# A two-layer network: the first layer's norms and SBUF products divided anew among VectorE, ScalarE and GpSimd

**Profile.** How to read it: one execution, slowest core, us unless ns; L and a number is a source line. 1 busy time by engine, 2 the same in 40 slices (tenths; PEclk the granted TensorE clock), 3 DMA queues, 4 the chain that set the end, 5 groups by cost and what they waited for, 6 DMA issues and landing times. The chain is left out here.

```text
span 2119.8 us, 35850 instructions
## 1 busy us (share of the span) xinstructions
PE 1829.8 (86%) x12301; PEld 1580.2 (75%) x12301; DVE 1392.0 (66%) x3120; ACT 1226.7 (58%) x1937; POOL 1111.6 (52%) x1027
## 2 busy tenths in 40 slices
PE   7977768988898989987778998799589999977998
PEld 7865657777777777776557887688489999966887
DVE  2479897796877877978988435333277777534333
ACT  3576667776776676766764544144166666542342
POOL 3057665564554555555777604365445555532564
PEclk9999889999998999998998999899789999978999
DMA  3032222112212122121221405111345535151113
GB/s 107 11 106 79 74 69 66 60 58 65 65 62 70 54 58 65 54 68 61 73 88 55 135 15 30 16 46 42 112 134 151 138 113 161 36 31 14 37 47 100
DMA packets 125275, 149.60 MB, mean 71 GB/s; under 512 B 14317, under 2 KB 69674, under 8 KB 125098
## 3 DMA queue, kind: packets, MB, share of 16 engines
q1 hardware_dynamic: 117930, 136.78, 24.0%
q0 software_dynamic: 7168, 10.53, 1.7%
HBM read 115.97 MB, written 31.29 MB: 69 GB/s over the span
## 5 line engine op out<-in xcount | busy, mean ns | idle before, releaser
L719 POOL TENSOR_TENSOR db<-du_m,bt 128x512 f32<-128x512 f32 x256 | 327.8, 1281 | 497.0 <-DVE bank L724 361.1
L750 POOL TENSOR_TENSOR y_m<-y_m,ph 128x512 f32<-128x512 f32 x240 | 323.4, 1349 | 0.0
L724 DVE TENSOR_TENSOR_SCAN bank<-bank,db 128x512 f32<-128x512 f32 x256 | 312.1, 1219 | 7.5 <-ACT bank L709 7.5
L709 ACT ACTIVATE bank<-dt_m,a_neg 128x512 f32<-128x512 f32 x256 | 176.6, 690 | 99.1 <-DVE ph L739 92.6
L739 DVE TENSOR_TENSOR ph<-bank,ct 128x512 f32<-128x512 f32 x240 | 165.8, 691 | 8.2
L1044 POOL TENSOR_TENSOR s_a<-s_a,mx_a 128x768 f32<-128x768 f32 x64 | 94.5, 1477 | 100.6 <-DVE mx_a L1245 100.6
L1276 PE MATMUL bank<-vb_a,pT_a 96*128 96x64 f32 x1024 | 121.5, 272 | 0.2 <-DVE o_a L1287 0.2
L1276 PEld LDWEIGHTS bank<-vb_a,pT_a 96*128 96x128 f32 x1024 | 119.4, 192 | 0.3 <-DVE o_a L1287 0.3
L332 PEld LDWEIGHTS bank<-dn,hf1b 128*128 128x128 f32 x680 | 94.9, 203 | 19.2 <-DVE x_all L392 11.7
L332 PEld LDWEIGHTS bank<-dn,hf2b 128*128 128x128 f32 x680 | 96.0, 205 | 15.5 <-DVE x_all L392 5.3
L332 PEld LDWEIGHTS bank<-dn,hf0a 128*128 128x128 f32 x688 | 95.5, 201 | 13.6 <-DVE x_all L392 5.7
(11 more groups left out here) (431 smaller groups left out, 5102.8 us busy)
## 6 DMA issues: line engine op xcount, KB each, us to landing
bt<-bc_rows SPq DMA_DIRECT2D x128, 256.0 KB, 3.6
ct<-bc_rows SPq DMA_DIRECT2D x128, 256.0 KB, 3.3
k_strips_a<-k_rows SPq DMA_DIRECT2D x32, 256.0 KB, 3.2
q_strips_a<-q_rows SPq DMA_DIRECT2D x32, 256.0 KB, 3.9
x_all<-in_L_attn_x SPq DMA_DIRECT2D x16, 256.0 KB, 3.2
q_rows<-q_hi_a SPq DMA_DIRECT2D x16, 256.0 KB, 3.0
q_rows<-q_lo_a SPq DMA_DIRECT2D x16, 256.0 KB, 3.2
k_rows<-k_hi_a SPq DMA_DIRECT2D x16, 256.0 KB, 3.3
```

Source lines behind the costliest of these rows:

```text
L709: eng.activation(DH[J % 2][:], dt[s % 2][:, j % NH, :], ACT.Exp, scale=a_neg[:, j % NH, j // NH:j // NH + 1]).then_inc(da_done.sem)
L719: eng.tensor_tensor(db[J % RD][:], du[s % 2][:, j % NH, :], bt[N % RB][:], ALU.mult).then_inc(db_done.sem)
L724: eng.tensor_tensor_scan(DH[J % 2][:], DH[J % 2][:], db[J % RD][:], 0.0, ALU.mult, ALU.add).then_inc(hs_done.sem)
L750: eng.tensor_tensor(y[s % 2][:, j % NH, :], y[s % 2][:, j % NH, :], ph[J % RP][:], ALU.add).then_inc(ys_done.sem)
```

**Starting point.**

| | us |
|---|---|
| median of 3 runs | 2125.77 |
| the profiled execution's own time | 2121.53 |
| its span | 2119.8 |
| busy: PE, VectorE, ScalarE, GpSimd | 1829.8, 1392.0, 1226.7, 1111.6 |

**Reference program.**

```python
x = x + 0.5 * ffn(layernorm(x), W_gate, W1, b1, W2, b2)   # 8 experts, top 2
x = x + attn(layernorm(x), ...)                           # the scan
x = x + 0.5 * ffn(layernorm(x), W_gate, W1, b1, W2, b2)
...
# attn(x):
skip = x
h = layernorm(x) * gamma + beta          # so x was normed twice
xi, z = split(h @ in_proj)
u = silu(conv4(xi)); dt, B, C = split(u @ x_proj); dt = softplus(dt @ dt_proj + b)
h_t = exp(dt * A) * h_{t-1} + (dt * u) * B_t     # 16 states, 256 channels
y = (sum_n h * C + u * D) * silu(z)
h = gelu(y @ out_proj) @ glu_w + glu_b
return h[:, :128] * sigmoid(h[:, 128:]) + skip
```

**Modification.**

- A's and F's norms: GpSimd computes (var + eps)^-0.5 as a power, and minus the mean times it; ScalarE applies both as scale and bias of an Identity. VectorE keeps the statistics.
- The scan's two norms come from one variance: with v the variance of x, the double norm's scale is (v(1 + eps) + eps^2)^-0.5. ScalarE writes the normed tile and, with scale 1 + (v + eps)^-0.5, the skip tile. The second statistics, and all four square roots, go.
- du = dt * u, y * sz and the last sum with skip move from VectorE to GpSimd.
- `db` gets a fourth buffer and is made one slot earlier; the loads of B start two slots earlier; side steps move by up to two slots. GpSimd's pipelines are woven like the other engines'.

```diff
+def norm_scales(eng, T, C, mv, mv_at, made, rnd, steps):
+    eng.wait_ge(mv, mv_at)
+    plus_eps(eng, T).then_inc(made.sem)
+    eng.tensor_scalar(T["nm"][:], T["mv"][:, :, 0], -1.0, None, ALU.mult).then_inc(made.sem)
+    eng.wait_ge(made.sem, made.at(rnd, steps[0]))
+    root_inverse(eng, T, T["rs"][:], C).then_inc(made.sem)
+    eng.wait_ge(made.sem, made.at(rnd, steps[2]))
+    eng.tensor_tensor(T["nm"][:], T["nm"][:], T["rs"][:], ALU.mult).then_inc(made.sem)
+
+def scaled(eng, T, dst, src):
+    for k in range(NT):
+        x = eng.activation(dst[:, k, :], src[:, k, :], ACT.Identity, bias=T["nm"][:, k:k + 1], scale=T["rs"][:, k:k + 1])
+    return x
...
 # ffn0, used for A and for F
+    PREP_PE, PREP_ACT, PREP_POOL = (25, 27), (24, 25, 25, 28), (23,)
+    PREP_DVE = (22, 22, 26, 27, 27, 27, 27, 29, 29, 29, 29)
...
+    def prep_pool(eng, s):
+        norm_scales(eng, T, C, pd.sem, pd.at(s, "mv"), pq, s, ("eps", "neg", "rs", "nm"))
+        yield
...
     def prep_act(eng, s):
-        eng.wait_ge(pd.sem, pd.at(s, "mv"))
-        root(eng, T, C["eps"]).then_inc(pa.sem)
+        if s >= 1:
+            eng.wait_ge(pp.sem, pp.at(s - 1, "T"))
+        eng.wait_ge(pq.sem, pq.at(s, "nm"))
+        scaled(eng, T, xn, x_at(s)).then_inc(pa.sem)
...
 # mamba
-    NJ, RP, RB, RD = NST * NH, 3, 3, 3
+    NJ, RP, RB, RD = NST * NH, 3, 3, 4
...
+    PREP_POOL = (11, 28, 28)
+    TAIL_PE, TAIL_ACT, TAIL_DVE, TAIL_POOL = (3, 4, 6), (3, 4, 6), (1, 1, 5, 7), (2, 2, 8)
...
         for v in SLOTS:
             if 0 <= v - LAG < END and (v - LAG) % NJ >= NH:
                 ysum(eng, v - LAG)
-            if 0 <= v + 2 < END:
-                times_b(eng, v + 2)
+            if 0 <= v + 3 < END:
+                times_b(eng, v + 3)
+            late.step(v)
+            side.step(v)
+            yield
...
+    def prep_pool(eng, s):
+        q = s % 2
+        eng.wait_ge(pd.sem, pd.at(s, "mv"))
+        eng.tensor_scalar(both[:, 0, :], T["mv"][:, :, 1], EPS, None, ALU.add).then_inc(pq.sem)
+        eng.tensor_scalar(both[:, 1, :], T["mv"][:, :, 1], 1.0 + EPS, EPS * EPS, ALU.mult, ALU.add).then_inc(pq.sem)
+        eng.tensor_scalar(nm[:], T["mv"][:, None, :, 0].to_broadcast([P, 2, NT]), -1.0, None, ALU.mult).then_inc(pq.sem)
+        eng.wait_ge(pq.sem, pq.at(s, "eps2"))
+        eng.tensor_tensor(rs[:], both[:], C["minus_half"][:, 0:1, None].to_broadcast([P, 2, NT]), ALU.pow).then_inc(pq.sem)
...
+        for h in range(NH):
+            eng.wait_ge(pd.sem, pd.at(s, f"sp{h}"))
+            eng.tensor_tensor(du[q][:, h, :], dt[q][:, h, :], u[q][:, h, :], ALU.mult).then_inc(pq.sem)
+            yield
+
+    def tail_pool(eng, s):
+        q = s % 2
+        for h in range(NH):
+            eng.wait_ge(td.sem, td.at(s, f"yd{h}"))
+            eng.tensor_tensor(y[q][:, h, :], y[q][:, h, :], sz[q][:, h, :], ALU.mult).then_inc(tq.sem)
+            yield
+        eng.wait_ge(td.sem, td.at(s, "go1"))
+        eng.tensor_tensor(o_at(s)[:], o_at(s)[:], skip[q][:], ALU.add).then_inc(tq.sem)
+        yield
...
     # front
-            W["pool"](eng)
-            M["pool"](eng)
+            weave((-12, A["pool"](eng)), (0, split_experts(eng)), (LM - NJ, M["pool"](eng)), (LB - 12, F["pool"](eng)))
```

More of the change, by code:

```diff
@@ L69, in ln_tiles @@
     return dict(stats=sb("stats" + tag, [P, NT, 6]), mv=sb("mv" + tag, [P, NT, 2]), sd=sb("sd" + tag, [P, NT]),
-                rs=sb("rs" + tag, [P, NT]), tick=sb("tick" + tag, [P, 1]))
+                rs=sb("rs" + tag, [P, NT]), nm=sb("nm" + tag, [P, NT]), tick=sb("tick" + tag, [P, 1]))
 def bn_stats(eng, T, src):
@@ L169, in ffn0_up @@
     W["raw_ld"] = [S.dma(f"f0_raw{r}_loaded", 2) for r in range(4)]
-    W["dn_ld"] = [S.dma(f"f0_down{e}_loaded") for e in range(E)]
+    W["dn_ld"] = [S.dma(f"f0_down{r}_loaded", 2) for r in range(4)]
     W["split"] = S.count("f0_weights_split", E, ("hi", "lo"))
@@ L184, in sync_experts @@
             eng.dma_start(raw[e % 4][:], w["up"](e)).then_inc(raw_ld[e % 4].sem, 16)
-            eng.dma_start(W["dn"][:, e, :, :], w["down"](e)).then_inc(W["dn_ld"][e].sem, 16)
+            if e >= 4:
+                eng.wait_ge(W["dn_ld"][e % 4].sem, W["dn_ld"][e % 4].at(e // 4 - 1))
+            eng.dma_start(W["dn"][:, e, :, :], w["down"](e)).then_inc(W["dn_ld"][e % 4].sem, 16)
     def pool(eng):
@@ L212, in ffn0 @@
     n = "f0" + tag
-    pd = S.count(n + "_prep_dve", NSEQ, ("stats", "mv", "rs", "out", "lo", "lg", "top", "sel", "sub", "pick", "sum", "rec", "mk"))
-    pa = S.count(n + "_prep_act", NSEQ, ("sd", "xT", "hi", "exp"))
+    pd = S.count(n + "_prep_dve", NSEQ, ("stats", "mv", "lo", "lg", "top", "sel", "sub", "pick", "sum", "rec", "mk"))
+    pa = S.count(n + "_prep_act", NSEQ, ("out", "xT", "hi", "exp"))
+    pq = S.count(n + "_prep_pool", NSEQ, ("eps", "neg", "rs", "nm"))
     pp = S.count(n + "_prep_pe", NSEQ, ("T", "gate"))
@@ L218, in ffn0 @@
     bias_p, bias_a, bias_d = S.count(n + "_bias_pe", NSEQ, ("T", "mm")), S.count(n + "_bias_act", NSEQ), S.count(n + "_bias_dve", NSEQ)
-    PREP_PE, PREP_ACT, PREP_DVE = (25, 27), (23, 25, 25, 28), (22, 22, 24, 24, 26, 27, 27, 27, 27, 29, 29, 29, 29)
+    PREP_PE, PREP_ACT, PREP_POOL = (25, 27), (24, 25, 25, 28), (23,)
+    PREP_DVE = (22, 22, 26, 27, 27, 27, 27, 29, 29, 29, 29)
     SLOTS = range(-12, END + 7)
+    def prep_pool(eng, s):
+        norm_scales(eng, T, C, pd.sem, pd.at(s, "mv"), pq, s, ("eps", "neg", "rs", "nm"))
+        yield
     def prep_pe(eng, s):
         q = s % 2
-        eng.wait_ge(pd.sem, pd.at(s, "out"))
+        eng.wait_ge(pa.sem, pa.at(s, "out"))
         XB.wait(eng)
@@ L264, in prep_dve @@
         bn_mean(eng, T).then_inc(pd.sem)
[L265 to L272, removed]
         yield
@@ L325, in pe @@
                 if s == 0 and c == 0:
-                    eng.wait_ge(W["dn_ld"][e].sem, W["dn_ld"][e].at(0))
+                    eng.wait_ge(W["dn_ld"][e % 4].sem, W["dn_ld"][e % 4].at(e // 4))
                 if c == 0:
@@ L399, in dve, with pool @@
             yield
+    def pool(eng):
+        side = Side(eng, prep_pool, PREP_POOL)
+        for v in SLOTS:
+            side.step(v)
+            yield
     def x_read(s):
-        return pd.sem, pd.at(s, "out")
+        return pa.sem, pa.at(s, "out")
     def done(s):
         return acc_done.sem, acc_done.at(s * E + E - 1)
-    return dict(pe=pe, act=act, dve=dve, x_read=x_read, done=done, slots=SLOTS, spent=[xT[:], hf[0][:], hf[1][:], hf[2][:]])
+    return dict(pe=pe, act=act, dve=dve, pool=pool, x_read=x_read, done=done, slots=SLOTS, spent=[xT[:], hf[0][:], hf[1][:], hf[2][:]])
 def mamba(S, C, sb, a, x_at, x_ready, o_at, o_free, rows_dram, DH, XM):
-    NJ, RP, RB, RD = NST * NH, 3, 3, 3
+    NJ, RP, RB, RD = NST * NH, 3, 3, 4
     END, LAG = NSEQ * NJ, 2
@@ L424, in mamba @@
     a_neg, conv_w = sb("a_neg", [P, NH, NST]), sb("conv_w", [P, NH, TAPS])
-    xn, xm, skip = sb("xn_m", [P, NT, D]), sb("xm_m", [P, NT, D]), two("skip", [P, NT, D])
+    xm, skip = sb("xm_m", [P, NT, D]), two("skip", [P, NT, D])
+    both, rs, nm, one_rs = sb("both_m", [P, 2, NT]), sb("rs2_m", [P, 2, NT]), sb("nm2_m", [P, 2, NT]), sb("one_rs_m", [P, NT])
     hT, xi = sb("hT", [P, SEQ]), sb("xi", [P, NH, TAPS - 1 + SEQ])
@@ L441, in mamba @@
     ready = S.count("m_consts_ready", 1, ("cols", "a"))
-    pd = S.count("m_prep_dve", NSEQ, ("stats", "mv", "rs", "out", "skip", "stats2", "mv2", "rs2", "out2", "h", "c00", "c10", "c01", "c11", "c02", "c12", "c03", "c13",
-                                      "sp0", "du0", "sp1", "du1"))
-    pa = S.count("m_prep_act", NSEQ, ("sd", "sd2", "e0", "e1", "e2", "e3", "u0", "u1", "x", "v0", "a0", "x0", "v1", "a1", "x1", "l0", "l1"))
+    pd = S.count("m_prep_dve", NSEQ, ("stats", "mv", "h", "c00", "c10", "c01", "c11", "c02", "c12", "c03", "c13", "sp0", "sp1"))
+    pq = S.count("m_prep_pool", NSEQ, ("eps", "eps2", "neg", "rs", "one", "nm", "du0", "du1"))
+    pa = S.count("m_prep_act", NSEQ, ("out", "skip", "e0", "e1", "e2", "e3", "u0", "u1", "x", "v0", "a0", "x0", "v1", "a1", "x1", "l0", "l1"))
     pp = S.count("m_prep_pe", NSEQ, ("T", "in0", "in1", "in2", "in3", "x", "dt0", "dt1"))
@@ L449, in mamba @@
     hs_done, ph_done, ys_done = S.count("m_scan_done", END), S.count("m_ph_done", END), S.count("m_ysum_done", NSEQ * (NJ - NH))
-    td = S.count("m_tail_dve", NSEQ, ("yd0", "yd1", "y20", "y21", "go0", "go1", "fin"))
+    td = S.count("m_tail_dve", NSEQ, ("yd0", "yd1", "go0", "go1"))
+    tq = S.count("m_tail_pool", NSEQ, ("y20", "y21", "fin"))
     tp, ta = S.count("m_tail_pe", NSEQ, ("op", "gl0", "gl1")), S.count("m_tail_act", NSEQ, ("gT", "sg0", "sg1"))
[L455 to L458, removed]
+    PREP_PE = (14, 16, 17, 18, 19, 24, 26, 27)
+    PREP_ACT = (13, 15, 16, 17, 18, 19, 22, 22, 24, 26, 26, 26, 27, 27, 27, 27, 27)
+    PREP_DVE = (9, 9, 15, 18, 18, 19, 19, 20, 20, 21, 21, 28, 28)
+    PREP_POOL = (11, 28, 28)
+    TAIL_PE, TAIL_ACT, TAIL_DVE, TAIL_POOL = (3, 4, 6), (3, 4, 6), (1, 1, 5, 7), (2, 2, 8)
```

(65 more changed lines are left out.)

**Estimate beforehand.** The prediction took VectorE as the first layer's limit where one network runs beside the scan, and TensorE where both do. Gains of 28 and 22 us gave 2126 - 50 = 2076 us, range 2035 to 2115.

**After the run.** The edit saved 3.4% of the run time.

The kernel after takes 2050.5 us, the median of 8 runs, against 2121.5 us of the kernel before in 8 runs: a ratio of 0.9661, with a 95% interval of 0.9642 to 0.9680, or 71 us less; one slow run of the kernel before, at 2674.9 us, is not in the ratio. The profiled execution takes 2047.81 us with a span of 2046.0 us; busy are TensorE (PE in the profile's lines) 1799.4, VectorE (DVE) 1266.0, ScalarE (ACT) 1192.9 and GpSimd (POOL) 1208.4 us.

The account below looks back on a forecast made before the run.

Parts of the forecast that it names:

- The stage with both mixtures, said to be worth 22 us: First layer, both networks beside the scan: fewer waits for late norms and product give TensorE 0.15 us a slot, 146 slots.
- 0.4 us of idle time a slot: Stage with both networks: TensorE's idle time in each of 146 slots, part of it waits for late norms and product.
- The stages with one mixture, said to be worth 28 us: First layer, one network beside the scan: VectorE is the limit; relieving it gives 0.25 us on each of 110 slots.
- 0.5 us a slot off VectorE: First layer: moved norms, products, sums and statistics take about 17 us a sequence of 32 slots from VectorE.
- the new limit on GpSimd: Stages with one network: VectorE falls to 2.6 us a slot, GpSimd rises from 2.63 to about 3.0.
- the count of 17 us a sequence: VectorE's relief for 32 slots: the scan's, A's and F's norms, products, sums, second statistics and reciprocals.
- the sum, 50 us: Whole kernel: 28 us from stages with one network plus 22 us from that with both; later layers stay.
- the lost square roots and the new scalings: ScalarE: losing four roots with 1.28 us table loads each and gaining sixteen short scalings comes out about even or better.
- The other side: Fuller GpSimd delays ScalarE and VectorE; one-network stages gain nothing, TensorE's stage loses 0.1 us a slot: about 2140 us.

**Why the prediction was right in direction and range, and wrong in two of its terms.**

**The main cause.** In the stretch where both mixtures and the scan run, TensorE waits less, above all for the gating product `y * sz` (13.9 us to 0.9), for F's norm (6.4 us to none) and for ScalarE's ReLU (30.8 us to 19.1), and its clock stays up. The stretch went from 671.9 to 606.2 us, which is 65.7 of the 73.8 us between the two profiled executions. Of it, 34.8 us are idle time of TensorE (67.5 to 32.7 us), and 30.9 us are shorter matmuls: the same matmuls took 604.4 us and then 573.5, at a mean granted clock of 0.94 and then 0.99.

**What put TensorE into waiting for the gating product was its place in VectorE's order, not VectorE's sum of work.** With the three products and sums put back on VectorE the kernel took 2059.7 us (0.9733 of the kernel before on the same chip, against 0.9661), the stretch 633.9, and TensorE waited 13.8 us for the gating product, as it had before (13.9). With as many spare products on VectorE, and the real ones on GpSimd, VectorE was as busy (493.0 against 487.5 us), the wait was 0.9 us, the stretch took 609.3 us and the kernel 2045.0 (0.9627). So 25 to 28 us of the stretch come from the gating product leaving VectorE's order; by the ratios of the whole kernel it is 15 to 22 us of the 71. VectorE's timeline before, at one of these waits:

```profile
510.39 1.93 DVE L687 SCALAR_TENSOR_TENSOR y_m<-u_m,cols,y_m 128x512 f32<-128x512 f32 x2
512.23 0.68 DVE L275 TENSOR_TENSOR xT_lo1a<-bank,xT_hi1a 128x512 fp32r<-128x512 f32 x1
512.83 1.22 DVE L724 TENSOR_TENSOR_SCAN bank<-bank,db 128x512 f32<-128x512 f32 x1
514.08 0.69 DVE L739 TENSOR_TENSOR ph<-bank,ct 128x512 f32<-128x512 f32 x1
514.69 2.92 DVE L691 TENSOR_TENSOR y_m<-y_m,sz_m 128x512 f32<-128x512 f32 x2
```

and the same place after, on VectorE and on GpSimd:

```profile
485.45 1.93 DVE L728 SCALAR_TENSOR_TENSOR y_m<-u_m,cols,y_m 128x512 f32<-128x512 f32 x2
486.80 2.96 POOL L570 TENSOR_TENSOR y_m<-y_m,sz_m 128x512 f32<-128x512 f32 x2 [0.63 <-DVE y_m L728]
```

Before, the sum that the product needs ended at 512.32 us and the product at 517.6, 5.3 us later, because a split, a scan and a product with C stood between; after, the sum ended at 487.38 us and GpSimd's product at 489.76, 2.4 us later.

**The norms cost on VectorE by what stands behind them.** With the scales applied by VectorE again the stretch took 633.8 us and the whole 2092.0 (0.9901); with sixteen spare scalings a sequence there that nobody reads it took 638.0 and 2099.3 (0.9896). In the first of these TensorE waited 12.0 us for the scan's normed tile, in the second 18.2 us for an operation that stands behind three groups of them in VectorE's order. The two stretches with one mixture also got longer, from 183.6 and 159.8 us to 193.9 and 166.1. These are prices in the new order of side steps: neither wait stands among those of the stretch in the kernel before, where of the norms only F's showed, with 6.4 us. So what moving the norms gave against the kernel before was not measured by itself. Norms and products each cost some 27.6 us of the stretch when put back alone; they were never put back together, so the two prices may not be added up and set against the 65.7.

**The stage with both mixtures, said to be worth 22 us.** The prediction took TensorE as its limit, counted 0.4 us of idle time a slot, and expected 0.15 us of it back on each of 146 slots. The mechanism was right and its size was not: the 148 slots gave 65.7 us, 0.44 us each. The step that failed is that only idle time was counted, and too little of it. Idle time gave 34.8 us (0.24 a slot). The clock gave nearly as much again, and the page showed it: 0.94 in that stage. Worked out from that row as an estimate, a mean of 0.94 with the two levels 1 and 0.5 is 12% of 671.9 us at the lower level, some 81 us; with matmuls that take about twice as long there (3.78 us for four against 1.96), staying up could give about 40 us, and 30.9 came.

**The stages with one mixture, said to be worth 28 us.** They gave 14.3 us (7.6 and 6.7). The prediction took 0.5 us a slot off VectorE there and put the new limit on GpSimd, with 3.0 us a slot. Both steps failed. VectorE's busy time fell by 17.0 and 16.7 us, 0.31 us a slot (in the stage with both mixtures it was 74.6 us, 0.50 a slot): the count of 17 us a sequence held the norms of both mixtures, and only one runs in these stages. And with the products taken off GpSimd, which left it busy for 6.9 and 6.5 us less, the stages took 183.9 and 157.2 us, no shorter than 183.6 and 159.8 beyond 3 us. The norms back on VectorE lengthen them by 16.6 us; what sets their length in the kernel after was not found, where GpSimd is busy for 150.6 of 183.6 us and VectorE for 162.4.

**What was luck.** That the sum, 50 us, came as near the measured 71 as it did is in part luck: the stage with both mixtures was put too low by 44 us, and the other two too high by 14.

**ScalarE.** The prediction held that the lost square roots and the new scalings come out about even or better, and they did: ScalarE's busy time in the middle stretch fell to 434.0 us with the roots alone taken off it, and from 477.2 to 453.6 us with the whole change. It did not matter: with the roots alone taken off, the kernel took 2116.5 us against 2116.2.

**The other side**, that a fuller GpSimd would hold up ScalarE and VectorE, did not come: ScalarE's wait for the scales of F was 1.3 us over 550 us. VectorE and GpSimd do slow each other: in the kernel before, a half of the gating product took 1.50 us on VectorE in the mean and 0.68 us in the last sequence, when GpSimd had finished (1159.8 us), and one of GpSimd's sums beside that product took 1.71 us (515.35 us) where their median is 1.28. The Trainium skill, Perfetto Trace Analysis, in the section Optimizing Scalar/DVE Operations, says of these two engines, which share a port to SBUF, that "offloading operations between those two might not help". The trace agrees that the product itself is no cheaper there, 1.50 us for a half on VectorE and 1.45 us on GpSimd. For this kernel the measurement decides: the move helped by 25 to 28 us in the middle stretch, since what it saved was the place in a queue.

**What stays open.** The second layer's code is unchanged, but its span from the end of the first was 862.4 us before and 870.6 after, and between 847.4 and 865.8 us in the profiled executions of the other kernels; the runs do not show why. The end of the first layer alone moved by 82 us, from 1257.4 to 1175.4. TensorE's waits for ScalarE's ReLU fell by 11.7 of the 34.8 us of idle time; they were 30.8 us before, 26.4 with the roots alone taken off ScalarE, and 19 to 20 us in every kernel made from the kernel after, whatever was put back, so no run shows which part of the change took them away: the second statistics and the first norm, the moved slots, or a load of VectorE that no longer reaches what it was (536.7 of 671.9 us before; at most 503.9 of 638.0 in those kernels). So the runs refute VectorE's sum of work as a cause only up to the latter. That the clock fell because of the waits is read from the order of events, a wait and then a clock of 0.58 and 0.57; no run held the clock apart from the waits.

**What to carry to other kernels.**

On an engine that works in order, look for the operation that the limiting engine waits for, and at what stands ahead of it; the sum of busy time did not tell two cases apart (VectorE busy for 493 us with products that nobody waits for, and the stretch took 609.3 us; 487 us with those that TensorE waits for, and it took 633.9). Move either that operation to an engine that is idle when its input is ready, even if it is no faster there, or the work ahead of it, and count for each wait of TensorE also the time at the lower clock that follows. Relief of an engine that no one waits for (ScalarE's square roots, 43 us in the stage) may bring nothing. And an order that is tightened makes new waits: the scalings of the norms cost some 50 us when put back on VectorE, through operations that TensorE had not waited for there in the kernel before.

**What the runs showed of the hardware that was not expected.**

- Slow matmuls can add as much again to the price of a wait, or less. With the products back on VectorE the middle stretch had 13.1 us more idle time of TensorE and 14.6 us more in matmuls, at a granted clock of 0.97; with the norms back it was 17.2 and 10.4 us, at 0.98. The output projection's matmuls, of the same shape and number, took 968 ns each in that stretch before, 1012 ns with the products back on VectorE, and 614 ns in the kernel after and with the spare products.
- The time of VectorE's operations with SBUF inputs depends on what GpSimd does meanwhile. With the products on VectorE, `y * sz` took 1498 ns while GpSimd was at work, and `dt * u`, the same shape, 692 ns, where GpSimd waits for it. With the norms back on VectorE, a 128x128 scaling took 987 ns in the mean for A's tile and 335 ns for F's; in the trace four scalings of the scan's tile took 3.19 us (at 557.62 us) while two of GpSimd's operations ran, and four of F's 1.10 us (at 565.66 us) with GpSimd idle. On ScalarE all took 479 to 484 ns. The Trainium skill, SBUF — State Buffer, in the section Who interferes with whom, says that an operation of VectorE with two SBUF inputs contends with one of GpSimd that reads SBUF, and that the pair of ports which they share is an exclusive lock; the doubled times of the products agree, and no run here shows which of the two engines held it.
- A power on GpSimd costs 1.04 us for 128x4 elements and 1.67 us for 128x8, so that two norms in one power were cheaper than two powers.
